# ViT tower kernel: the FFN's first block transposed in fp32 before it is quantised, and the first images loaded in pieces over both queues, split by partitions

**Trace summary.** How to read it: one execution, slowest core, us unless ns; L and a number is a source line. 1 busy time by engine, 2 the same in 40 slices (tenths; PEclk the granted TensorE clock), 3 DMA queues, 4 the chain that set the end, 5 groups by cost and what they waited for, 6 DMA issues and landing times.

```text
span 134.5 us, 1781 instructions
## 1 busy us (share of the span) xinstructions
PE 107.7 (80%) x589; PEld 71.9 (53%) x589; DVE 119.9 (89%) x248; ACT 73.4 (55%) x143; POOL 36.9 (27%) x50
## 2 busy tenths in 40 slices
PE   0578979993999998799999149499999975999900
PEld 0568967992863856458888012244344322775500
DVE  0599979999979999999997999698999998999990
ACT  3204314421884249579934957479999905990000
POOL 6300000002000000582289500007777700024800
PEclk9999999998569999999999955999999999599995
DMA  3999940000000000000410570047000000002475
GB/s 98 346 421 333 419 186 2 0 0 0 0 0 0 7 0 0 0 0 0 81 36 5 111 125 0 0 91 143 0 0 0 7 0 0 0 0 78 156 213 177
DMA packets 10938, 10.21 MB, mean 76 GB/s; under 512 B 8370, under 2 KB 8626, under 8 KB 10802
## 3 DMA queue, kind: packets, MB, share of 16 engines
q1 hardware_dynamic: 10642, 9.59, 23.9%
q10 hardware_dynamic: 288, 0.52, 1.1%
HBM read 6.05 MB, written 2.10 MB: 61 GB/s over the span
## 4 chain that ended last, share of the span: by engine, by line
DVE 60%; PE 23%; issue 7%; DMA 3%; POOL 2%; ACT 2%; DVEq 0%
PE bank L619 13%; DVE stats L998 4%; DVE middle L1208 4%; DVE state_mem L1215 4%; PE bank L438 4%; DVE wabs L1038 4%; DVE xmax L1095 3%; DVE early L988 3%; DVE early L985 3%; DVE raw L1240 3%; PE bank L498 3%; DVE h L1089 3%; DMA early<-in_x 3%; DVE middle L909 2%; POOL h L400 2%
## 5 line engine op out<-in xcount | busy, mean ns | idle before, releaser
L425 POOL TENSOR_TENSOR early<-raw,state_mem 128x512 f32<-128x512 f32 x10 | 13.0, 1297 | 18.9 <-ACT raw L882 18.9
L619 PE MATMUL bank<-state_mem,wqT 128*128 128x512 bf16 x80 | 17.7, 380 | 0.5 <-DVE state_mem L1174 0.5
L400 POOL TENSOR_TENSOR h<-h,bias_rows 128x512 f32<-128x512 f32 x8 | 9.9, 1270 | 24.9 <-DVE state_mem L1081 24.9
L443 PE MATMUL bank<-restart,ident 128*128 128x512 bf16 x39 | 12.5, 467 | 4.8 <-DVE xmax L1095 4.8
L632 PE MATMUL bank<-wqT,middle 128*128 128x256 bf16 (+1 forms) x96 | 14.3, 299 | 1.0 <-DVE middle L1208 1.0
L875 ACT ACTIVATE state_mem<-bank,gscale 128x512 f32<-128x512 f32 x22 | 14.4, 699 | 1.1 <-PE bank L619 0.8
L567 PE MATMUL bank<-mixer_w,early 128*128 128x256 f32 x64 | 14.5, 382 | 0.0
L1184 DVE TENSOR_REDUCE amax<-early 128x1 f32<-128x1024 f32 x11 | 13.2, 1210 | 0.4 <-POOL early L425 0.4
L567 PEld LDWEIGHTS bank<-mixer_w,early 128*128 128x128 f32 x64 | 11.9, 190 | 2.6 <-issue 1.1
L619 PEld LDWEIGHTS bank<-state_mem,wqT 128*128 128x128 bf16 x80 | 7.3, 98 | 10.5 <-DVE early L1192 1.8
L781 ACT ACTIVATE early<-h,nmr,rstd 128x256 f32<-128x256 f32 x23 | 11.9, 588 | 1.8 <-DVE nmr L1006 1.8
(11 more groups left out here) (145 smaller groups left out, 216.8 us busy)
## 6 DMA issues: line engine op xcount, KB each, us to landing
out<-early SPq DMA_DIRECT2D x7, 256.0 KB, 2.7
early<-in_x SPq DMA_DIRECT2D x1, 1024.0 KB, 9.2
wT<-in_dot_weights SPq DMA_DIRECT2D x1, 784.0 KB, 7.2
raw<-in_gate_rows SPq DMA_DIRECT2D x1, 768.0 KB, 10.8
raw<-in_up_rows SPq DMA_DIRECT2D x1, 768.0 KB, 12.2
raw<-in_down_rows SPq DMA_DIRECT2D x1, 768.0 KB, 13.6
early<-in_x ACTq DMA_DIRECT2D x2, 256.0 KB, 4.9
early<-in_x SPq DMA_DIRECT2D x2, 256.0 KB, 4.7
```

What stands on the lines that cost most here:

```text
L400: nc.gpsimd.tensor_tensor(rows, rows, bias.unsqueeze(1).to_broadcast([P, 2, C]), ALU.add).then_inc(biased, 1)
L425: nc.gpsimd.tensor_tensor(act[:, u, :], up_s[:, m % UPS, :], silu[:, u % SIL, :], ALU.mult).then_inc(pool_act_ready, 1)
L443: nc.tensor.matmul(into[:, :], ident16[:, :], restart[:, 0:PAIR // 2].bitcast(bf16), start=True, stop=True)
L619: last = nc.tensor.matmul(dst[:, :], w, xqT[:, k, :, c, :], start=(c == 0), stop=(c == CH - 1))
```

**Old kernel.**

| what | value |
|---|---|
| median of 2 runs | 137.8 us |
| profiled execution: time, span | 136.22 us, 134.5 us |
| mean granted TensorE clock | 0.926 |
| VectorE, TensorE busy in the span | 89%, 80% |
| chain of waits: VectorE, TensorE | 60%, 23% |
| granted clock, 72 to 78 us / 78 to 84 us | 0.91 / 0.52 |
| granted clock, 84 to 87.7 us / 87.7 to 92 us | 1.00 / 1.00 |
| 11 fillers ahead of the maximum's spread | 79.27 to 84.00 us |
| DMA share and rate, 4 to 12 us | 1.00, 369 GB/s |
| landing after issue: dot weights / second half of the images | 7.2 us / 9.2 us |
| first use of these two | 11.92 us / 13.12 us |

**Task.**

```python
# 1. tokeniser: three Haar levels, band weights from dot products, synthesis back to 256x256
aw = sigmoid(cur.reshape(B, -1) @ Wa + ba); rec = cur * aw[:, :, None]
w = softmax(flat @ Wd + bd)                      # three weights of one level
rec = _idwt2(rec, h * w0, v * w1, d * w2)        # for each level; rec is h
# 2. h = h + mixer(layernorm(h)): a scan over 256 rows with 64 states, plus a 256x256 product
# 3. h = h + ffn(layernorm(h)):
def _act_fake_quant(x, clip_factor):
    scale = sigmoid(clip_factor) * max(abs(x)) / 127
    return clip(round(x / scale), -128, 127) * scale
xq = _act_fake_quant(x, clip_x[0])
gate = einsum('bsh,ih->bsi', xq, _weight_fake_quant(w_gate))   # 704 x 256
up = einsum('bsh,ih->bsi', xq, _weight_fake_quant(w_up))
h = _act_fake_quant(silu(gate) * up, clip_down[0])
return einsum('bsi,hi->bsh', h, _weight_fake_quant(w_down))
```

**Patch.** In the FFN, TensorE now transposes the normalised fp32 rows of block 0 straight after all mixer additions, ahead of the maximum, into two whole PSUM banks. Once the inverse scale is there, VectorE scales and rounds one bank to int16 and ScalarE the other, and VectorE clamps both into the bf16 tile that the matmuls read. The quantised, untransposed copy of block 0 is gone, and the counts on `xq_ready` start one lower. The fillers ahead of the spread are 8 instead of 11, those behind it 5 instead of 3. At the start, each of the four two-row pieces of the first half is loaded by two DMAs, partitions 0 to 63 on the sync queue and 64 to 127 on ScalarE's, where before whole pieces alternated between the queues. Left out of the diff is only the part on semaphores (`first_ready` is new, `xqT_dve_ready` is gone).

```diff
@@ -174,6 +174,7 @@
         xq_i = state_mem.take([P, HALVES, R, C], i16, 2)
         xq = state_mem.take([P, HALVES, R, C], bf16, 2)
         xqT = state_mem.take([P, NBLK, TPB, CH, P], bf16, 2)
+        first_i = state_mem.take([P, CH, BLK], i16, 2)
         NU = NBLK * NT + NBLK // 2
         SIL, UPS = 5, 2
         silu = state_mem.take([P, SIL, BLK])
@@ -190,7 +191,7 @@
         up_s = raw.take([P, UPS, BLK])
         middle.clear()
         act_q = middle.take([P, NU, BLK], bf16, 2)
-        WARM_NORM, WARM_PROJECT, WARM_FFN, WARM_DOWN, WARM_SCALE = 2, 4, 11, 12, 3
+        WARM_NORM, WARM_PROJECT, WARM_FFN, WARM_DOWN, WARM_SCALE, WARM_FIRST = 2, 4, 8, 12, 3, 5
         NPAIR = HALVES * R // 2
         state_mem.clear()
         scaled = state_mem.take([P, 4, 2 * C])
@@ -203,9 +204,9 @@
         def own(half, k):
             return bank[OWN[half] + k]

-        def xq_bank(c):
-
-            return bank[6 + c][:, :].bitcast(bf16)[:, 0:BLK]
+        def xn_bank(c):
+
+            return bank[6 + c][:, :]

         DN_BANK = own(0, 1)

@@ -324,8 +326,7 @@
         def _(sp_eng):
             xv = x.rearrange("(h b) (s r) c o -> h (b s) r (c o)", h=HALVES, s=S)
             for n, rows in enumerate(FIRST_LOADS):
-                if n % 2 == 0:
-                    sp_eng.dma_start(xt[:, 0, rows, :], xv[0][:, rows, :]).then_inc(x_in[n], 16)
+                sp_eng.dma_start(xt[0:P // 2, 0, rows, :], xv[0][0:P // 2, rows, :]).then_inc(x_in[n], 16)
             sp_eng.dma_start(wT[:, :], dot_weights).then_inc(wT_in, 16)
             sp_eng.dma_start(xt[:, 1, :, :], xv[1]).then_inc(x_in[-1], 16)
             sp_eng.dma_start(bias10[:, :], row_params[0:1, 2 * C:2 * C + NW]).then_inc(rows_sem, 16)
@@ -344,7 +345,7 @@
                 sp_eng.dma_start(wqT[:, 24 + c:36:CH, :], wdn_q[:, c, :], transpose=True).then_inc(wqT_in[2], 16)
             for k in range(1, NBLK):
                 half, g = divmod(k, R // TPB)
-                sp_eng.wait_ge(xq_ready, k + 1)
+                sp_eng.wait_ge(xq_ready, k)
                 sp_eng.dma_start(xqT[:, k, :, :, :].rearrange("p i c n -> p (i c) n"),
                                  xq[:, half, g * TPB:(g + 1) * TPB, :].rearrange("p r c -> p (r c)"),
                                  transpose=True).then_inc(xqT_in[k], 16)
@@ -582,11 +583,11 @@

             def first_block_transposed():

-                pe.wait_ge(xq_ready, 1)
+                pe.wait_ge(xn_ready, XN_ALL + TPB)
+                pe.wait_ge(mix_added, R)
                 for c in range(CH):
                     for i in range(TPB):
-                        last = transpose(xq_bank(c)[:, i * P:(i + 1) * P],
-                                         xq[:, 0, i, c * P:(c + 1) * P], ident16[:, :])
+                        last = transpose(xn_bank(c)[:, i * P:(i + 1) * P], xn[:, 0, i, c * P:(c + 1) * P], ident[:, :])
                     last.then_inc(xqT_psum, 1)

             def gate_up(u):
@@ -594,8 +595,7 @@
                 t, k0, k1 = units[u]
                 k = max(k0, k1 or 0)
                 if u == 0:
-                    pe.wait_ge(xqT_dve_ready, 1)
-                    pe.wait_ge(xqT_ready, 1)
+                    pe.wait_ge(xqT_ready, CH)
                     pe.wait_ge(wqT_in[0], 16)
                     pe.wait_ge(wqT_in[1], 16)
                 if u == 2:
@@ -655,7 +655,7 @@
                         last.then_inc(down_done, 1)

             pe.wait_ge(ident_ready, 1)
-            pe.wait_ge(x_in[0], 16)
+            pe.wait_ge(x_in[0], 32)
             for _ in range(10):
                 nc.tensor.matmul(own(0, 0)[:, 0:P], ident[:, :], ident[:, :], start=True, stop=True)
             for m in range(3):
@@ -693,12 +693,12 @@
             mix_state(1, range(R // 2))
             pe.wait_ge(mix_added, R // 2)
             down_scales_spread()
+            first_block_transposed()
             pe.wait_ge(xmax_ready, 1)
             keep_warm(WARM_FFN, own(1, 3))
             pe.wait_ge(xtop_ready, 1)
             spread(own(1, 2)[:, 0:P], xtop[:, 0:1]).then_inc(xtops_psum, 1)
-            keep_warm(WARM_SCALE, own(1, 3))
-            first_block_transposed()
+            keep_warm(WARM_FIRST, own(1, 3))
             for u in range(NU):
                 gate_up(u)

@@ -813,8 +813,7 @@

             xv = x.rearrange("(h b) (s r) c o -> h (b s) r (c o)", h=HALVES, s=S)
             for n, rows in enumerate(FIRST_LOADS):
-                if n % 2:
-                    sc.dma_start(xt[:, 0, rows, :], xv[0][:, rows, :]).then_inc(x_in[n], 16)
+                sc.dma_start(xt[P // 2:P, 0, rows, :], xv[0][P // 2:P, rows, :]).then_inc(x_in[n], 16)
             nc.scalar.preload_act_table_set("natural_log_exp_and_others")
             sc.wait_ge(own_ready, 1)
             for level, (lo, hi) in enumerate(((0, 3), (3, 6), (6, NW))):
@@ -858,11 +857,10 @@
             normalise(1, 1, range(LAST_ACT_ROWS))
             nc.scalar.preload_act_table_set("silu_and_others")

+            sc.wait_ge(xqT_psum, 2)
             sc.wait_ge(xinv_ready, 1)
+            nc.scalar.activation(first_i[:, 1, :], xn_bank(1), ACT.Copy, scale=xinv[:, :]).then_inc(first_ready, 1)
             nc.scalar.activation(xq_i[:, 0, TPB:R, :], xn[:, 0, TPB:R, :], ACT.Copy, scale=xinv[:, :]).then_inc(xqi_ready, 1)
-
-            sc.wait_ge(xqT_psum, 1)
-            nc.scalar.activation(xqT[:, 0, :, 0, :], xq_bank(0).rearrange("p (i n) -> p i n", i=TPB), ACT.Copy).then_inc(xqT_ready, 1)
             sc.wait_ge(gscale_ready, 1)
             for u, (t, k0, k1) in enumerate(units):
                 sc.wait_ge(gate_done, u + 1)
@@ -912,7 +910,7 @@

                 if n == 0:
                     for loaded, rr in zip(x_in[:-1], FIRST_LOADS):
-                        dve.wait_ge(loaded, 16)
+                        dve.wait_ge(loaded, 32)
                         step = across(xt[:, half, :, :], rr)
                         if rr.stop in (R // 2, R):
                             seq.wait(step)
@@ -1168,10 +1166,17 @@
                     seq.link(ts(xq_i[:, half, rows, :], xn[:, half, rows, :], xinv[:, 0:1], None, ALU.mult))
                 ts(xq[:, half, rows, :], xq_i[:, half, rows, :], QMAX, -QMAX - 1.0, ALU.min, ALU.max).then_inc(xq_ready, 1)

-            quantise_input(0)
+            def first_block_clamped(c):
+
+                ts(xqT[:, 0, :, c, :], first_i[:, c, :].rearrange("p (i n) -> p i n", i=TPB), QMAX, -QMAX - 1.0,
+                   ALU.min, ALU.max).then_inc(xqT_ready, 1)
+
+            dve.wait_ge(xqT_psum, 1)
+            seq.link(ts(first_i[:, 0, :], xn_bank(0), xinv[:, 0:1], None, ALU.mult))
+            first_block_clamped(0)
             ts(gscale[:, :, :], wscale[:, 0:2, :], xscale[:, 0:1], None, ALU.mult).then_inc(gscale_ready, 1)
-            dve.wait_ge(xqT_psum, 2)
-            nc.vector.tensor_copy(xqT[:, 0, :, 1, :], xq_bank(1).rearrange("p (i n) -> p i n", i=TPB)).then_inc(xqT_dve_ready, 1)
+            dve.wait_ge(first_ready, 1)
+            first_block_clamped(1)
             quantise_input(1)
             dve.wait_ge(gscale_ready, 1)
             quantise_input(2)
```

More of the change, by code:

```diff
@@ L248, in build_tower @@
         xqi_ready, gscale_ready = sem("xqi_ready"), sem("gscale_ready")
+        first_ready = sem("first_ready")
         xq_ready, xqT_psum, xqT_ready = sem("xq_ready"), sem("xqT_psum"), sem("xqT_ready")
@@ L251, in build_tower @@
         amax_ready, ainv_ready = sem("amax_ready"), sem("ainv_ready")
-        xqT_dve_ready, up_out, pool_act_ready = sem("xqT_dve_ready"), sem("up_out"), sem("pool_act_ready")
+        up_out, pool_act_ready = sem("up_out"), sem("pool_act_ready")
         acti_ready, actq_ready = sem("acti_ready"), sem("actq_ready")
```

**Effect.** Slower: a run takes 1.1% more time than it did.

The changed kernel took 138.91 us (median of 27 runs, 136.48 to 141.15) where the kernel before took 137.69 us (median of 26, 135.25 to 139.33). The ratio is 1.011, with a 95% interval of 1.007 to 1.015: about 1.5 us slower. All kernels of this study scatter over 2 to 5 us, in good part with the stretches in which TensorE's clock is low, so ratios compare only those runs of each kernel that lie within 1.5% of its fastest. The profiled execution took 138.91 us, with a span of 137.2 us and a mean granted clock of 0.912, against 136.22, 134.5 and 0.926.

The account below looks back on a forecast made before the run. It took the first image piece to bound the start and the path from inverse scale to first matmul the FFN. Gains of 0.7 + 0.9 = 1.6 us gave 134.6 from 136.2; with the higher median, 135.9 us, between 134.3 and 137.4.

Parts of the forecast that it names:

- What bounds the start: At the start: only the image bounds the kernel; VectorE's first addition begins at 4.73 us, when the first piece lands.
- Given both queues, the first piece lands after 0.3 to 0.4 MB, at about 4.0 us: Image loading at the start: the first piece, spread over both queues, lands earlier than 4.73 us, gaining 0.7 us.
- Later pieces still arrive in time: Image loading at the start: nobody waited for the later pieces before, and they still land in time; no loss counted.
- the 0.7 us of the sum: At the start: gain claimed from the first image piece landing at about 4.0 us, with VectorE then working without a gap.
- Dot weights and second half not charged: Loads behind the first images: issued about 0.9 us later, but formerly landed 3.0 and 1.7 us before use; cost nothing.
- The FFN's hand-over gives 0.9 us: Before the FFN, finished inverse scale to first matmul: 2.41 us becomes about 1.5 with transposes moved ahead; gain 0.9 us.
- VectorE's queue as a risk: In the FFN: part of the gain may be lost to VectorE's queue at 94 us; no size given.
- The strongest way to the other side, the clock: Before the FFN: eight fillers let TensorE idle, clock stays 0.52 through 40 matmuls, costing 8 us: 143 us; slower, chance 0.04.

**Why the prediction was wrong.**

The kernel was forecast at 135.9 us: the two gains, 0.7 us at the start and 0.9 us ahead of the FFN, were taken off the profiled 136.2, which gives 134.6, and 1.3 us were put on since the median was higher. It came out at a median of 138.91 us, slower than before by a ratio of 1.011 (1.007 to 1.015). The cause is the first images' loading in transfers of half the partitions. With the old loading, and 11 fillers instead of 8, the changed kernel ran at 0.990 of before (0.986 to 0.994); with the new loading and the same 11 fillers at 1.0095 (1.0043 to 1.0147). Step by step:

- **What bounds the start: right.** VectorE starts when the first piece lands and passes lateness on: in the changed kernel the first transposes were 1.81 us late (12.30 us instead of 10.49), and the inverse scale, 75 us on, 1.99. With two half-partition transfers a queue it was 1.04 and 1.16. Single profiles prove this poorly, though: in four of the eight the 12 first transposes themselves take 1.0 to 1.3 us longer, and with the old loading and 8 fillers the inverse scale was 1.51 us late behind transposes that were 0.15 late.
- **"Given both queues, the first piece lands after 0.3 to 0.4 MB, at about 4.0 us": wrong, and the step that failed.** It took the rate for given and let the first piece pass ahead of the others. (By the rates of the kernel before 0.4 MB had moved by 3.7 us; the 0.3 us from there to 4.0 have no term.) The first piece came at 5.24, 4.79 and 4.88 us in the three profiles with this loading (4.73 before), when 0.71, 0.60 and 0.66 MB of all transfers had moved: the pieces still travelled side by side. An issue of a half-partition transfer held its queue for 0.55 to 0.83 us, one of a whole piece for 0.39 to 0.48, and there were four a queue instead of two. And in the changed kernel the DMA engines, with a busy share of 0.99 from 4.5 to 6 us, moved 255 GB/s where they had moved 360. Up to 7.5 us the kernel before had moved 1.82 MB, the three with this loading 1.16 to 1.19.
- **Split or number of transfers: the split weighs more.** Cut into just as many transfers, but by rows, each over all partitions, the images came at 1.61 MB up to 7.5 us, the first piece landed at 4.08 us, with issues of 0.45 us, and the kernel took the time of before (1.0035, 0.9973 to 1.0097). With only two half-partition transfers a queue 1.42 MB had moved by then, and it stayed slow (1.0095, 1.0035 to 1.0154); there, however, up to 0.68 of the 1.04 us of lateness comes from waiting for a first piece of double size. So both the split and the number lower the rate, and the split lowers it more. That the split alone costs time in the whole kernel is likely and not shown: the ratios of the new loading alone, 1.0057 (0.9993 to 1.012), and of the cut by rows overlap, and only their profiles and the medians of all their runs (139.57 and 137.61 us) lie apart.
- **"Later pieces still arrive in time": wrong.** The last one was waited for 0.93 us in the profile of the changed kernel and 1.67 us with 11 fillers; sent at 2.9 us, it landed 7.1 and 7.4 us later, where the last piece of the kernel before had landed at about 7 us. With the loading changed alone it was just in time, and the transposes were only 0.4 us late. Even loading by rows, with a first piece 0.65 us early, gained just 0.17 us at the transposes, as VectorE waited 0.40 us for the second piece: the 0.7 us of the sum were not to be had by an earlier first piece alone.
- **Dot weights and second half not charged: right in effect only.** In the changed kernel they were issued 1.6 and 1.8 us later, not 0.9. The dot weights landed at 11.2 us, the second half at 13.7; both were used later, at 13.73 and 14.93 us, because the start itself was late. At the old times of use, 11.92 and 13.12 us, the second half would have been missing, and with the loading changed alone VectorE did wait 0.26 us for it.
- **The FFN's hand-over gives 0.9 us: right in mechanism, too large.** From the end of the inverse to the first product it was 1.75 to 1.77 us instead of 2.45, a gain of 0.7. The difference is 0.29 us that VectorE stands idle between the inverse and its read of PSUM, which the sum did not have; what that idle time is for, no run tells. At full clock just 0.2 us of the gain reached the last maximum (26.03 us from the inverse's start instead of 26.22): VectorE's clamp of the last block ran 1.47 us beside GpSimd's product instead of 0.43, TensorE waited, and its first 40 products took 9.37 us instead of 8.86. The prediction named VectorE's queue as a risk and took nothing off.
- **The strongest way to the other side, the clock: it happened, at a fifth of its price, and is not the main cause.** It was priced at 8 us. In the profile the first products ran at a clock of 0.50, and 40 matmuls took 10.49 us instead of 8.86, 1.6 us more. Two kernels with the old FFN and 11 fillers showed 10.49 and 10.46 us in their profiles, and the full change with 11 fillers was still at 1.0095. So the 1.39 us that this profile loses behind the hand-over cannot be laid to the change on its evidence alone. But a share of the 8 fillers is not excluded: with the new FFN both profiles with 8 have the low clock at the first products (after 2.50 and 2.12 us of idle TensorE ahead of the maximum's spread), and both with 11 have not (1.61 and 0.30 us).

Why the FFN part with 11 fillers gives a whole per cent where 0.2 us are seen at its own place, the clocks of the runs tell: its 10 runs had a mean granted clock of 0.959 in the median, the kernel before 0.922 in the same round. Between the runs of the ratio with a clock of 0.935 to 0.955, 4 and 7 of them, the difference is 136.10 us against 136.33, again 0.2. In the same band 6 runs of the full change with 11 fillers take 137.51 us, so at like clock the loading costs 1.4 us, by few runs. Why the clock is higher with the FFN part stays open; in the one profile of it the stretch that is missing lies at 34 to 40 us, in code that did not change. Open, too, are the share of the long issues, and why the last piece is so late in two profiles of three.

The Trainium skill, in "SBUF — State Buffer", section "Can I just issue two DMAs to hit both halves?", says that two transfers to the two partition halves serialize on the same DMA engines, with 6% more bandwidth than one alone. The runs agree in that the split gains nothing; how much it loses beside whole transfers is seen here, 270 and 296 GB/s instead of 360 and 407. The Trainium skill, in the section "Who interferes with whom" of the page "SBUF — State Buffer", has VectorE's two-port modes and GpSimd take one pair of ports in turn, and the one that comes second wait to the end. With the FFN part and 11 fillers the clamp began at 89.27 us, after GpSimd's product (89.19 to 90.46), and ended at 90.74: the trace agrees. In the kernel before the order was the other way, the clamp at 90.55 us took its 0.43 us, and the product that began at 90.60 took 1.51 instead of 1.27.

**What to carry to other kernels.**

Cut a load that must land early by rows, so that each transfer keeps all 128 partitions; transfers of half the partitions on two queues came with longer issues, a lower rate and, with four a queue, in two profiles of three with a last piece 3 us late. When a change has two parts, price each by a run of its own: here one part gained 1% and the other took 2%. Read a gain at the next place where all engines meet, not where it arises: 0.7 us at the first product were 0.2 us at the last maximum. And where the clock scatters, compare runs of like clock: of the 1% that one part gained, only about 0.2 us, by few runs, were its own work.

**What the runs showed of the hardware.**

- The issue of an image piece on either queue took 0.39 to 0.48 us for 128 partitions, whether of 256 KB (2 KB a partition) or 128 KB (1 KB a partition), and 0.55 to 0.83 us for 64 partitions, whether of 128 or 256 KB. The smaller transfer was the dearer to issue. It is not the shape alone: the issue of the dot weights, the same in all kernels, took 0.58 to 0.61 us right behind half-partition transfers and 0.42 to 0.43 behind whole ones.
- From 4.5 to 7.5 us DMA engines at a busy share of 1.03 to 1.06 moved 270 to 296 GB/s with half-partition transfers and what the sync queue had behind them, and 360 to 407 at 0.99 to 1.02 in the kernel before. From 3 to 4.5 us the same two kernels moved 290 and 287. The busy share alone says little of the rate.
- Up to 110 us, TensorE's granted clock falls to 1.2 GHz (0.50) somewhere between 76 and 87 us in all eight profiles, between 32 and 43 us in seven, and once more between 85 and 93 us in four of them, two with the new FFN code and two with the old; in two with the new loading it also falls between 11 and 19 us. Ahead of the fall near 77 us TensorE had been idle (4.78 us before the fillers in the kernel before). One such stretch costs up to 1.6 us in the FFN's first 40 matmuls, as much as all that the change was to bring. The Trainium skill, in "TensorE: Matmul & The Clock Gate", section "What's actually happening", has the low clock as the default that activity lifts. The fillers agree: 11 of them took 4.73 us (0.43 us each) in the kernel before, where the clock was low until about the last of them, and 3.32 us in a profile in which it rose under them at about 80 us.
